# A mixture-of-experts stage: when the late experts' weights are loaded, and how the last four tokens are dispatched

**Profiler page.** How to read it: one execution, slowest core, us unless ns; L and a number is a source line. 1 busy time by engine, 2 the same in 40 slices (tenths; PEclk the granted TensorE clock), 3 DMA queues, 4 the chain that set the end, 5 groups by cost and what they waited for, 6 DMA issues and landing times. The chain is left out here.

```text
span 1373.7 us, 22731 instructions
## 1 busy us (share of the span) xinstructions
PE 1025.6 (75%) x6216; PEld 748.4 (54%) x6216; DVE 881.9 (64%) x2473; ACT 696.7 (51%) x2071; POOL 423.0 (31%) x434
## 2 busy tenths in 40 slices
PE   6888879999898997888877464444433999877780
PEld 5547545776456774466655352322223787766670
DVE  3337896778878778788789178885011444456666
ACT  2146556555565655656656123332313777666670
POOL 1000120111201111111121125777752676655560
PEclk9899999999999999998988756776666999999995
DMA  9195346723366342661220192222247555666654
GB/s 226 62 313 177 120 142 242 239 82 133 117 214 208 95 135 91 214 217 55 70 62 17 56 344 82 106 103 109 106 157 230 163 178 177 201 214 195 194 165 185
DMA packets 158829, 212.77 MB, mean 155 GB/s; under 512 B 33658, under 2 KB 113153, under 8 KB 156686
## 3 DMA queue, kind: packets, MB, share of 16 engines
q1 hardware_dynamic: 140810, 174.87, 40.3%
q0 software_dynamic: 15616, 34.72, 6.9%
q10 hardware_dynamic: 2312, 2.10, 0.5%
HBM read 110.34 MB, written 109.62 MB: 160 GB/s over the span
## 5 line engine op out<-in xcount | busy, mean ns | idle before, releaser
L552 ACT ACTIVATE pr<-ps,negm 128x128 f32<-128x128 f32 (+3 forms) x512 | 265.4, 525 | 238.8 <-DVE negm L781 238.6
L781 DVE TENSOR_REDUCE negm<-ps 128x2 f32<-128x256 f32 (+3 forms) x256 | 209.1, 817 | 64.3 <-PE ps L977 64.1
L1285 POOL DMA_INDIRECT y_rows<-x2t x192 | 189.6, 987 | 141.1 <-ACT x2t L1359 73.2
L431 POOL TENSOR_TENSOR ysq<-y 128x512 f32<-128x512 f32 (+1 forms) x20 | 20.8, 1039 | 570.7 <-DVE y L735 570.7
L975 PE MATMUL ps<-k,q 128*128 128x128 f32 (+3 forms) x512 | 182.3, 416 | 17.1 <-ACT pr L552 12.5
L1278 POOL DMA_INDIRECT x_pages<-wres,slot x136 | 132.7, 975 | 66.2 <-issue 36.2
L790 DVE SCALAR_TENSOR_TENSOR pr<-pr,coef 128x128 f32<-128x128 f32 (+3 forms) x256 | 149.5, 585 | 2.3
L1350 ACT COPY hsh<-wres 128x512 f32 x192 | 118.8, 619 | 61.2 <-issue 55.1
L987 PE MATMUL ps<-ident,pr 128*128 128x128 f32 x640 | 123.8, 295 | 26.8 <-DVE att_t L799 25.7
L1766 PE MATMUL ps<-hsh,hid 128*128 128x256 f32 x384 | 128.1, 416 | 20.0 <-DVE hid L1612 16.1
L1753 PE MATMUL ps<-ident,x2t 128*128 128x128 f32 x384 | 81.3, 295 | 67.7 <-DMA x2t<-x_pages 67.6
(11 more groups left out here) (268 smaller groups left out, 1809.3 us busy)
## 6 DMA issues: line engine op xcount, KB each, us to landing
x_pages<-empty_row SPq DMA_DIRECT2D x48, 544.0 KB, 4.8
x2t<-x_pages SPq DMA_DIRECT2D x192, 128.5 KB
head_scratch<-qs SPq DMA_DIRECT2D x32, 512.0 KB, 3.9
head_scratch<-ks SPq DMA_DIRECT2D x32, 512.0 KB, 4.3
q<-head_scratch SPq DMA_DIRECT2D x128, 128.0 KB, 2.8
k<-head_scratch SPq DMA_DIRECT2D x64, 256.0 KB, 3.4
xraw<-in_x_dram SPq DMA_DIRECT2D x4, 2048.0 KB, 10.4
wres<-in_L_ffn_up_w_dram SPq DMA_DIRECT2D x8, 1024.0 KB, 11.8
```

The costliest lines, as they stand in the source:

```text
L552: e = nc.scalar.activation(pr[:, n % 2, m, po[i]:po[i] + nk], score_view(i)[:, m, :], ACT.Exp, bias=negm[:, n % 2, i, m:m + 1], accum_out= ...
L781: nc.vector.tensor_reduce(negm[:, n % 2, i, :], score_view(i), AX_X, ALU.max, negate=True).then_inc(max_sb, 1)
L1285: nc.gpsimd.indirect_dma_start(ys[:, :], bass.IndirectOffsetOnAxis(xg[:, u, IDW:IDW + 1].bitcast(U32), 0), y[:, i % WB, :], None, bounds_c ...
```

**Old kernel.**

| | before |
|---|---|
| device time, median of 3 runs | 1381.07 us (1379.17 to 1382.45) |
| profiled execution, its own time | 1375.41 us |
| its span | 1373.7 us |
| TensorE busy, share of the span | 1025.6 us, 75% |
| VectorE | 881.9 us, 64% |
| ScalarE | 696.7 us, 51% |
| GpSimd | 423.0 us, 31% |
| dispatch scatters (L1278) | 136, 975 ns each |
| result scatters (L1285) | 192, 987 ns each |
| DMA share from 840 to 880 us, in the dispatch | 0.28 |
| late and early weight loads | 16 of 1024 KB |

**Computes.**

```python
h = tok(x)                                            # gated token mixer: 4 x 512 tokens of 256 values
h = concatenate([cls_tok, h], axis=1)                 # 4 x 513 = 2052 tokens
h = h + attn(layernorm(h))                            # differential attention, 16 heads
xf = layernorm(h).reshape(-1, 256)
tidx, tw = route(xf, router_w, correction_bias)       # 8 of 64 experts for each token, by groups
combine = zeros((T, E)).at[arange(T)[:, None], tidx].add(tw)
def body(acc, ew):                                    # for each of the 64 experts
    wu, wd, c = ew                                    # wu 256x128, wd 128x256
    return acc + c[:, None] * (relu2(xf @ wu) @ wd), None
routed, _ = scan(body, zeros_like(xf), (up_w, down_w, combine.T))
shared = relu2(xf @ shared_up_w) @ shared_down_w
return h + (routed + shared)
```

**Patch.** The late experts are the last 24 instead of the last 32. Their weights are loaded in transfers of 4 experts, up and down weights apart (12 transfers of 512 KB instead of 8 of 1024 KB). The first is issued behind the row load of page 8, and one more behind each of the next eleven row loads, in place of all of them ahead of page 8. The 8 experts that are no longer late are loaded with the early ones. The last tile's four tokens are tagged ahead of the scatters of the tile before it; their 32 rows, with the number of the token and that of the slot in each, are stored to DRAM (`x_last`) and loaded back with one row in each of 32 partitions, and one scatter sends them to their pages.

```diff
@@ -67,6 +67,7 @@
     PAGES = (TOPK * N + (P - 1) * NX + NX - TOPK) // P
     YR = NT * P * TOPK
     xs = nc.dram_tensor("x_pages", [PAGES * P, XW], F32, kind="Internal").ap()
+    x_last = nc.dram_tensor("x_last", [B * TOPK, XW], F32, kind="Internal").ap()
     ys = nc.dram_tensor("y_rows", [YR, D], F32, kind="Internal").ap()
     head_dram = nc.dram_tensor("head_scratch", [2, 2, NG, HG, 2, HS, 4, S], F32, kind="Internal").ap()
 
@@ -1122,10 +1123,13 @@
         wst = hsh
         XB = 3
         IN_LOOP = NTI // 2 // UB
-        LATE = NX - 32
+        LATE = NX - 24
+        LQ = 4
         late = wres[:, LATE * WC:NX * WC]
         oacc = late[:, 0:NT * D].rearrange("p (t d) -> p t d", d=D)
         xc = late[:, NT * D:NT * D + XB * TOPK * XW].rearrange("p (k j n) -> p k j n", k=XB, j=TOPK)
+        xc_end = NT * D + XB * TOPK * XW
+        xc_last = late[0:B * TOPK, xc_end:xc_end + XW]
 
         def yin(t):
             if t < IN_LOOP:
@@ -1175,8 +1179,8 @@
                     sp.dma_start(dst[:, a:z, :], src[b * T:b * T + S, :].rearrange("(t p) d -> p t d", p=P)
                                  ).then_inc(h2_in[b], 16)
                 if b == 0:
-                    sp.dma_start(rw_raw[0:NX, :], router_w).then_inc(w_in, 16)
-                    sp.dma_start(bias[:, :], correction_bias.partition_broadcast(P)).then_inc(w_in, 16)
+                    sp.dma_start(rw_raw[0:NX, :], router_w).then_inc(small_in, 16)
+                    sp.dma_start(bias[:, :], correction_bias.partition_broadcast(P)).then_inc(small_in, 16)
             for src, dst in ((h_dram, acc), (o_dram, oacc)):
                 sp.dma_start(dst[0:B, NT - 1, :], src.rearrange("(b t) d -> b t d", b=B)[:, S, :]
                              ).then_inc(h2_in[B], 16)
@@ -1187,24 +1191,32 @@
             sp.dma_start(wsh[:, :, DC * I:WC], shared_down_w.rearrange("(n p) d -> p n d", p=P)
                          ).then_inc(shared_in, 16)
 
-            def load_experts(a, z, landed):
+            def load_up(a, z, landed):
                 sp.dma_start(w_of[:, a:z, 0:DC * I].rearrange("p e (c i) -> p e c i", c=DC),
                              up_w[a:z].rearrange("e (p c) i -> p e c i", c=DC)).then_inc(landed, 16)
+
+            def load_down(a, z, landed):
                 sp.dma_start(w_of[:, a:z, DC * I:WC], down_w[a:z].rearrange("e i d -> i e d")).then_inc(landed, 16)
 
             for a in range(0, LATE, 8):
-                load_experts(a, a + 8, early_in)
+                load_up(a, a + 8, early_in)
+                load_down(a, a + 8, early_in)
+
+            last = (NT - 1) % XB
+            sp.wait_ge(xc_sb, NT)
+            sp.wait_ge(id_sb, NT + 1)
+            sp.dma_start(x_last.rearrange("(b j) n -> b j n", j=TOPK), xc[0:B, last, :, :]).then_inc(small_in, 16)
+            sp.wait_ge(small_in, 3 * 16)
+            sp.dma_start(xc_last, x_last).then_inc(small_in, 16)
 
             def load_rows(i, u):
                 sp.dma_start(xg[:, u, 0:D + 1], xs[bass.ds(i * P, P), 0:D + 1]).then_inc(xg_in[u], 16)
 
             for k in range(XB):
-                sp.wait_ge(xc_out[k], 16 * TOPK * len(range(k, NT, XB)))
+                sp.wait_ge(xc_out[k], 16 * TOPK * len(range(k, NT - 1, XB)) + 16 * (k == last))
             sp.wait_ge(sup_ps, (B + 1) * NS)
             for i in range(UB):
                 load_rows(i, i)
-            for a in range(LATE, NX, 8):
-                load_experts(a, a + 8, late_in)
 
             def load_body(k):
                 for u in range(UB):
@@ -1217,7 +1229,17 @@
                              ys[P * TOPK * t:P * TOPK * t + TOPK * m, :].rearrange("(p j) d -> p (j d)", j=TOPK)
                              ).then_inc(landed(t)[0], 16)
 
-            with sp.Fori(1, HALF) as k:
+            LATE_BODIES = 1 + (NX - LATE) // LQ * 2 // UB
+            parts = 0
+            for k in range(1, 1 + LATE_BODIES):
+                for u in range(UB):
+                    sp.wait_ge(y_out[u], k * 16)
+                    load_rows(k * UB + u, u)
+                    if parts < 2 * (NX - LATE) // LQ:
+                        a = LATE + LQ * (parts // 2)
+                        (load_up, load_down)[parts % 2](a, a + LQ, late_in)
+                        parts += 1
+            with sp.Fori(1 + LATE_BODIES, HALF) as k:
                 load_body(k)
             for k in range(HALF, NB):
                 load_body(k)
@@ -1260,7 +1282,7 @@
             nc.gpsimd.iota(page_no[:, :], [[PAGES // 2, 2]], base=0, channel_multiplier=1,
                            allow_small_or_imprecise_dtypes=True).then_inc(pool_c2, 1)
 
-            for t in range(NT):
+            def tag(t):
                 m, k = rows[t], t % XB
                 if t >= XB:
                     pool.wait_ge(xc_out[k], 16 * TOPK * (t // XB))
@@ -1271,13 +1293,27 @@
                 pool.wait_ge(pool_c2, 10)
                 nc.gpsimd.tensor_copy(xc[0:m, k, :, IDW:IDW + 1].bitcast(I32).rearrange("p j a -> p (j a)"),
                                       ids[0:m, t, :]).then_inc(id_sb, 1)
+
+            for t in range(NT - 1):
+                k = t % XB
+                tag(t)
+                if t == NT - 2:
+
+                    tag(NT - 1)
+                    pool.wait_ge(slot_sb, NG2)
+                    nc.gpsimd.tensor_copy(xc[0:B, (NT - 1) % XB, :, IDW + 1:IDW + 2].bitcast(I32)
+                                          .rearrange("p j a -> p (j a)"), slot[0:B, NT - 1, :]).then_inc(id_sb, 1)
                 pool.wait_ge(id_sb, t + 1)
                 pool.wait_ge(xc_sb, t + 1)
                 pool.wait_ge(slot_sb, group_of[t] + 1)
                 for j in range(TOPK):
                     nc.gpsimd.indirect_dma_start(
-                        xs[:, :], bass.IndirectOffsetOnAxis(slot[0:m, t, j:j + 1].bitcast(U32), 0),
-                        xc[0:m, k, j, :], None).then_inc(xc_out[k], 16)
+                        xs[:, :], bass.IndirectOffsetOnAxis(slot[:, t, j:j + 1].bitcast(U32), 0),
+                        xc[:, k, j, :], None).then_inc(xc_out[k], 16)
+            pool.wait_ge(small_in, 4 * 16)
+            nc.gpsimd.indirect_dma_start(
+                xs[:, :], bass.IndirectOffsetOnAxis(xc_last[:, IDW + 1:IDW + 2].bitcast(U32), 0),
+                xc_last, None).then_inc(xc_out[(NT - 1) % XB], 16)
 
             for i in range(NTI):
                 u = i % UB
@@ -1381,7 +1417,7 @@
             body(0, True, False)
             with act.Fori(1, LATE // UB - 1) as k:
                 body(k, False, False)
-            act.wait_ge(late_in, 16 * 2 * ((NX - LATE) // 8))
+            act.wait_ge(late_in, 16 * 2 * ((NX - LATE) // LQ))
             with act.Fori(LATE // UB - 1, NB - 1) as k:
                 body(k, False, False)
             body(NB - 1, False, True)
...
```

More of the change, by code:

```diff
@@ L1136, in vit_layer @@
         w_of = wres[:, :].rearrange("p (e n) -> p e n", n=WC)
-        names = """clear_sb pad_sb w_in shared_in early_in late_in sum_sb st_sb2 mv_sb2 veps_sb2 rs_sb2 nmr_sb pool_c2
+        names = """clear_sb pad_sb small_in shared_in early_in late_in sum_sb st_sb2 mv_sb2 veps_sb2 rs_sb2 nmr_sb pool_c2
             x2_sb x2_ps x2t_sb rw_ps rw_sb logit_ps sig_sb route picked_sb before_sb rank_ps slot_sb w8_sb
@@ L1142, in vit_layer @@
             xt_ps xgt_sb wst_sb up_ps relu_sb hid_sb2 down_ps y_sb2 yacc_sb""".split()
-        (clear_sb, pad_sb, w_in, shared_in, early_in, late_in, sum_sb, st_sb, mv_sb, veps_sb, rs_sb, nmr_sb, pool_c2,
+        (clear_sb, pad_sb, small_in, shared_in, early_in, late_in, sum_sb, st_sb, mv_sb, veps_sb, rs_sb, nmr_sb, pool_c2,
          x2_sb, x2_ps, x2t_sb, rw_ps, rw_sb, logit_ps, sig_sb, route, picked_sb, before_sb, rank_ps, slot_sb, w8_sb,
@@ L1458, in choose @@
                 dve.wait_ge(sig_sb, g + 1 + (z == NT))
-                dve.wait_ge(w_in, 2 * 16)
+                dve.wait_ge(small_in, 2 * 16)
                 dve.wait_ge(pool_c2, 10)
@@ L1653, in _ @@
             pe.wait_ge(pool_c2, 7)
-            pe.wait_ge(w_in, 2 * 16)
+            pe.wait_ge(small_in, 2 * 16)
             for c in range(DC):
```

**Estimate beforehand.** GpSimd's back-to-back dispatch scatters set the time until the handover, then late weights hold the row loads; gains of 7.6 and 14 us, together 21.6 us, should reach the end: 1359.5 us, range 1351 to 1369.

**After the run.** Change in run time: -1.5%.

The changed kernel took 1359.11 us (median of 4 runs, 1355.94 to 1359.44) beside 1380.12 us for the kernel before (1372.96 to 1382.45): a ratio of 0.9851, interval 0.9812 to 0.9891. Run again, beside eleven new runs of before, it took 1360.71 against 1377.39 us, 0.9876 (0.9847 to 0.9906). So the gain is 17 to 21 us. The profiled span fell from 1373.7 to 1357.5 us.

The account below looks back on a forecast made before the run.

Parts of the forecast that it names:

- the dispatch: At the handover to the expert loop, one scatter replaces the last tile's eight: first row load 7.6 us earlier.
- the late loads: Weights between the row loads of pages 7 and 8: 22.8 us lost before, 9 us after, 14 us gained.
- What the late loads cost before: From page 0's scatter to page 10's, ten pages took 37.0 us and should have taken 14.2: 22.8 us lost.
- What they cost after: Twelve pages of 0.79 MB at 347 GB/s: 10 us over the steady pace; buffers hide part, 9 us lost.
- The 2 MB moved to the early loads: These weights load beside the dispatch, which leaves the DMA engines mostly idle (share 0.28).
- The strongest way to the other side: Halves on the row loads' queue block each next row, 5 us a page for twelve pages: 1394 us; slower 0.03.

**Why the prediction was right in its sum, and where one term was off.**

**The main cause.** The time fell by two parts that add up within the noise: the expert loop starts about 8 us earlier, because seven scatters fewer stand ahead of it, and its first 24 pages take 11 to 13 us less, because fewer weights are loaded late, and not all of them ahead of one row load. With the dispatch change alone the kernel took 1369.15 us, 7.3 less than the 1376.45 of before (ratio 0.9937 to 0.9981, so 2.6 to 8.7 us); with the change of the late loads alone 1367.02, 9.4 less (0.9905 to 0.9945, 7.6 to 13.1 us). Together they took 16.7 us in one comparison (1377.39 to 1360.71) and 21.0 in another (1380.12 to 1359.11). The forecast was 1359.5 us, within 1351 to 1369. That it lies within 0.4 us of the first comparison is in part luck: the dispatch was put too low and the late loads too high, and from the 1377.39 us of the other comparison the same 21.6 us would have given 1355.8, where 1360.71 was measured.

**The dispatch: seven scatters fewer was worth what they cost.** The forecast took eight scatters of the last four tokens, 8.3 us from the first to the last, and replaced them by one, with 0.7 us of small copies against it: 7.6 us. Over the kernels with the one scatter, the way from the first dispatch scatter to the result of page 0 was 178.6 us (mean of six), without it 187.0 us (mean of two): 8.5 us. The mechanism is as forecast; the term was a little small because the copies cost next to nothing. GpSimd's step from the last scatter of one tile to the first of the next, where the copies now stand, went from 1.46 us (993.04 to 994.50) to 1.55 (993.61 to 995.16), and the step to the four tokens, where a copy went away, from 1.48 us (1003.39 to 1004.87) to 1.27 (1004.03 to 1005.30). The trip of the 32 rows through DRAM was hidden: they were stored at 995.09 us, loaded back at 997.72 and not needed before 1005.30.

**What the late loads cost before: right.** The forecast read 22.8 us lost in the first ten pages, from the gap of 19.34 us while 8.4 MB stood ahead of page 8's rows. Without any late load (its pages used the weights of the early experts) the first 24 pages took 34.6 us, and 57.3 before: 22.7 us. The wait has two parts, which the timeline of SyncE before shows (start us, duration us, what it issued):

```profile
1019.00 0.43 SPq L1191 DMA_DIRECT2D wres<-in_L_ffn_up_w_dram  x1
1019.48 0.58 SPq L1193 DMA_DIRECT2D wres<-in_L_ffn_down_w_dram  x1
1020.10 2.12 SPq L1191 DMA_DIRECT2D wres<-in_L_ffn_up_w_dram  x1
1022.26 3.33 SPq L1193 DMA_DIRECT2D wres<-in_L_ffn_down_w_dram  x1
1025.63 4.52 SPq L1191 DMA_DIRECT2D wres<-in_L_ffn_up_w_dram  x1
...
1036.79 3.61 SPq L1193 DMA_DIRECT2D wres<-in_L_ffn_down_w_dram  x1
1040.79 21.10 SPq L1199 DMA_DIRECT2D x2t<-x_pages  x9
```

The first two loads were issued in 0.43 and 0.58 us, the others in 2.12 to 4.52 us each, so SyncE was held from 1019.00 to 1040.40 us by issuing alone. Only then, at 1040.79, could it issue the row load of page 8, though the result scatter of page 0, which frees its buffer, had started at 1023.15; and the load took another 8.78 us to land. With the 12 smaller loads together ahead of page 8 the issuing took 14.5 us (1010.00 to 1024.53), and with them spread each was issued in 0.43 to 0.94 us. The gap stands ahead of page 6's result and not page 8's because TensorE transposes the rows of page i + 2 before it computes the last product of page i.

**What they cost after: the step that was mis-sized.** The forecast added up bytes, those of one late transfer of 512 KB (a half), one row load and one scatter, 0.79 MB a page at 347 GB/s for twelve pages, and called it 9 us lost and so 14 gained. Measured against the same floor the loss is 12.0 us in one profile and 10.3 in another, the gain 10.7 and 12.4, and 9.4 us in the time of the kernel with this part alone. Summing bytes was not the whole model. The DMA engines were full from 1020 to 1040 us (share 1.02, 339 GB/s), but from 1040 to 1060 only to a share of 0.64, and GpSimd had 10 scatters in each of the two windows against 15 in the next. With four more halves, 2.1 MB, the 24 pages took 47.0 us against 46.6 and 44.9 in the two profiles of the change, and from 1040 to 1060 us the DMA engines moved 302 GB/s where they had moved 198: room was left. By the chain of waits, what holds the loop back is the round trip of a row buffer, which the forecast did not price. A result scatter must land before the next rows are asked for, and both get slower beside the halves: 4.77 and 5.26 us for scatters on the chain, 5.00 and 7.08 us for row loads, against a median of 2.5 us for scatters in this stretch without late loads and 2.08 us for the first row load. With eight buffers and 1.42 us a page a buffer has 11.4 us for its round; the two transfers alone take 9.8 to 12.3 us, and the products stand between them. That the landing times rise with the halves is shown by leaving the halves out; that this round trip rather than another wait makes up the whole loss of 10 to 12 us is read from the chain, and no run with more buffers was made.

The Trainium skill, DMA: Bandwidth & Descriptors, section Queues, rings and completion order, says that an engine takes the descriptors of one ring in order and goes round-robin between queue rows a packet at a time. By that rule a row load waits for the halves issued ahead of it on SyncE's queue, while a scatter on GpSimd's queue is slowed but not held for all of them. The trace agrees: beside the spread halves scatters on the chain took about 5 us, and before the change, beside the 1024 KB transfers, the six result scatters landed in a median of 5.8 us, while the row load of page 8, behind the transfers, took 8.78 us from its issue at 1040.79.

**Which half of the loads change did it.** The forecast did not split it into fewer experts and spread halves; the runs did. Compared in the stretch of the first 24 pages: 32 experts together 57 us, 24 together 48.9, 32 spread 47.0, 24 spread 44.5 to 46.6. Each alone brings 8 to 10 us, and the second adds 0.4 to 4.4. They are two ways to the same gain, not two gains. That spreading is worth anything in the whole time once there are only 24 is open: 0.9891 against 0.9876 with overlapping intervals.

**The 2 MB moved to the early loads** cost nothing that can be seen: from the first load of the stage to the first dispatch scatter it was 52.8 us before (782.78 to 835.55) and 52.8 after (783.51 to 836.32); in three kernels with 32 late experts 52.5 to 52.9 us, in five with 24 52.6 to 52.8.

**Where the sum went.** The forecast had 21.6 us. The traces show 18.4 us at page 24 (1080.47 to 1062.09) and 16.2 at the end. Page 0 began 7.65 us earlier, and the 24 pages took 10.7 us less. From page 24 to 96 nothing was lost (101.6 us before, 101.7 after). From page 96 on the result scatters, whose code is the same, took 161.8 us in the profile before and 163.9 and 167.6 us in two profiles of the changed kernel; in the other five kernels they took 161.6 to 166.2 us. The profile before is near the low end of a spread that two profiles of one code show by themselves, so this loss is not shown to be an effect of the change, nor is it ruled out.

**The strongest way to the other side** was a row load blocked for 5 us a page behind each half, 1394 us. Blocking is real, 5.00 and 7.08 us on the chain, but the loads overlap in eight buffers: the longest step between two result scatters of the first 24 pages was 3.5 us (1026.32 to 1029.85), and the mean 1.94.

**What to carry to other kernels.**

When transfers that are wanted later stand in one queue ahead of transfers that are wanted next, look for the one long wait that follows (here 19.34 us) and either have fewer of them there or put them between the urgent ones; try each alone, since either may bring nearly all. Price the spread version by the round trip of a buffer under load and not by bytes over bandwidth alone. And an indirect scatter of four partitions costs GpSimd nearly as much as one of 128, so gather thin ones into one, if a detour to lay the rows out fits under other work.

**What the runs showed of the hardware.**

An indirect scatter's time on GpSimd hardly depends on its rows: 0.88 us for 4 partitions of 272 values, 0.88 for 32 and 0.96 to 0.98 for 128, each with 0.30 us ahead of it.

A transfer's issue is not always cheap for the engine that issues it: of eight loads of 1024 KB in a row, SyncE issued the first in 0.43 us and the fifth in 4.52 us.

The one long gap also cost TensorE its clock. In the kernel with 24 experts together the granted clock from 1020 to 1040 us, with 7.27 us of matmuls in 20, was 0.66 on average, between the two levels 0.5 (1.2 GHz) and 1.0 (2.4 GHz); with the halves spread, and 13.97 us of matmuls, it was 0.91. Before the change, with no matmul recorded from 1028.72 to 1049.71 us, it stood at 0.5 from 1035 to 1055 us, and four matmuls of the up product took 0.85 us there (at 1050.38) and 0.45 us at 1064.16, with the granted clock at 1.00. What this adds to the cost of the gap was not measured by itself. Beside the spread loads it is not the clock that holds the loop: with 32 late experts the granted clock was 1.00 from 1040 to 1060 us, and TensorE was busy only 13.76 of the 20 us.
